# Waits by bank and by part, reordered ScalarE and VectorE queues at two seams, and weight passes moved to GpSimd

**Profile.** How to read it: one execution, slowest core, us unless ns; L and a number is a source line. 1 busy time by engine, 2 the same in 40 slices (tenths; PEclk the granted TensorE clock), 3 DMA queues, 4 the chain that set the end, 5 groups by cost and what they waited for, 6 DMA issues and landing times. The chain is left out here.

```text
span 1443.4 us, 26942 instructions
## 1 busy us (share of the span) xinstructions
PE 1323.2 (92%) x9696; PEld 1226.7 (85%) x9696; DVE 1023.8 (71%) x1818; ACT 867.8 (60%) x1478; POOL 282.9 (20%) x169
## 2 busy tenths in 40 slices
PE   6999979999999999999579999999998976999897
PEld 5999979999999999999578988888887865888785
DVE  6500158888888888888553356679799878799982
ACT  4533267687768668667253346766777774666634
POOL 5400033262346226344300010001000000000000
PEclk9999989999999999999799999999999997999998
DMA  7334111142223115413745469669997965754301
GB/s 259 132 131 152 67 55 59 58 146 89 85 102 102 58 58 171 149 58 93 198 124 177 125 155 262 188 186 320 249 270 208 281 252 197 262 179 165 131 1 59
DMA packets 70400, 216.96 MB, mean 150 GB/s; under 512 B 6336, under 2 KB 7232, under 8 KB 65344
## 3 DMA queue, kind: packets, MB, share of 16 engines
q1 hardware_dynamic: 64640, 174.18, 33.6%
q0 software_dynamic: 5696, 41.95, 13.4%
HBM read 131.69 MB, written 84.41 MB: 150 GB/s over the span
## 5 line engine op out<-in xcount | busy, mean ns | idle before, releaser
L67 PE MATMUL bank<-xT_hT_woT_measT_hi,fold_then_intT_hi 128*128 x768 | 220.9, 288 | 9.2 <-DVE fold_then_intT_lo L926 6.3
L68 PE MATMUL bank<-xT_hT_woT_measT_lo,fold_then_intT_hi 128*128 x768 | 218.4, 284 | 0.0
L69 PE MATMUL bank<-xT_hT_woT_measT_hi,fold_then_intT_lo 128*128 x768 | 218.3, 284 | 0.0
L67 PE MATMUL bank<-q_then_out_parts,xT_hT_woT_measT_hi 128*128 128x256 f32 x480 | 140.8, 293 | 25.0 <-ACT attn_f_then_z L1284 24.4
L67 PE MATMUL bank<-fold_then_intT_hi,attn_hi 128*128 128x512 f32 x384 | 151.1, 394 | 10.6 <-DVE attn_lo L1451 10.6
L67 PEld LDWEIGHTS bank<-xT_hT_woT_measT_hi,fold_then_intT_hi 128*128 128x128 f32 x768 | 148.4, 193 | 13.1 <-issue 7.0
L68 PE MATMUL bank<-fold_then_intT_lo,attn_hi 128*128 128x512 f32 x384 | 150.5, 392 | 0.0
L69 PE MATMUL bank<-fold_then_intT_hi,attn_lo 128*128 128x512 f32 x384 | 150.4, 392 | 0.0
L68 PEld LDWEIGHTS bank<-xT_hT_woT_measT_lo,fold_then_intT_hi 128*128 128x128 f32 x768 | 148.6, 193 | 0.0
L69 PEld LDWEIGHTS bank<-xT_hT_woT_measT_hi,fold_then_intT_lo 128*128 128x128 f32 x768 | 148.5, 193 | 0.0
L68 PE MATMUL bank<-q_then_out_parts,xT_hT_woT_measT_hi 128*128 128x256 f32 x480 | 138.3, 288 | 0.0
(11 more groups left out here) (232 smaller groups left out, 3707.9 us busy)
## 6 DMA issues: line engine op xcount, KB each, us to landing
attended<-oT_split SPq DMA_DIRECT2D x17, 2048.0 KB, 7.2
q_then_out_parts<-attended POOLq DMA_DIRECT2D x60, 512.0 KB, 8.5
states<-z_out SPq DMA_DIRECT2D x32, 768.0 KB, 4.4
carry<-states SPq DMA_DIRECT2D x34, 512.0 KB, 5.3
folded_weights<-fold_out SPq DMA_DIRECT2D x32, 384.0 KB, 2.3
carry<-folded_weights SPq DMA_DIRECT2D x32, 384.0 KB, 4.2
_of_others_then_products<-states SPq DMA_DIRECT2D x34, 256.0 KB, 5.8
cosines_of_pairs<-cosines SPq DMA_DIRECT2D x34, 256.0 KB, 2.7
```

What stands on the lines that cost most here:

```text
L67: nc.tensor.matmul(out, lh, rh, start=first, stop=False)
L68: nc.tensor.matmul(out, lh, rl, start=False, stop=False)
L69: return nc.tensor.matmul(out, ll, rh, start=False, stop=last)
```

**Timings so far.**

| | before |
|---|---|
| median of 3 runs | 1445.81 us (1444.6 to 1446.04) |
| profiled execution: its own time, its span | 1445.26 us, 1443.4 us |
| TensorE matmul busy | 1323.2 us (92%) |
| VectorE busy | 1023.8 us (71%) |
| ScalarE busy | 867.8 us (60%) |
| GpSimd busy | 282.9 us (20%) |
| mean granted TensorE clock | 0.966 |

**Reference program.**

```python
sr, si = enc(x, er_*), enc(x, ei_*)          # gelu(layernorm(x W1^T + b1)) W2^T + b2, as (B, N, D)
q, k, v = projections of sr and si           # real and imaginary
ar, ai = complex q k^T                       # over the 4 states of a token, by head
w = softmax(sqrt(ar**2 + ai**2 + 1e-8) / sqrt(HD))
attn_r, attn_i = (w vr) Wo_r^T + bo_r, (w vi) Wo_i^T + bo_i
R = attn_r int_Wr[n]^T - attn_i int_Wi[n]^T  # for each state n
I = attn_r int_Wi[n]^T + attn_i int_Wr[n]^T
f = cos(phase between states i and j) * strength[i, j]
sup = sum over i, j of f * (R_j, I_j), divided by its norm
mr, mi = complex sup meas_M^T
out = gelu(layernorm(sqrt(mr**2 + mi**2) post_W^T + post_b))
```

**Change tried.** In the encoder, the wait for all eight `h_add`s before the folds becomes one wait for each of the first four banks. At the end of the attention stage VectorE expands both parts of the weights, one head after the other; GpSimd's expansion there goes, the int difference of state 0 goes to the head of VectorE's queue in the next stage, and six instead of five pieces of the output projection stand ahead of the last weighted sum. In the interaction stage the attention's high part waits for the one third of the product that read the old one, ScalarE's order changes, and GpSimd forms the differences of states 1 to 3 and the measure weights' low parts. Some lines only moved are left out below.

```diff
@@ encoder, TensorE
+                    if j < NFB:
+                        pe.wait_ge(s_add, TILES - NFB + j + 1)
                     pe.wait_ge(s_fout, folds_before(ri, c) + j + 1)
...
-            pe.wait_ge(s_add, TILES)
@@ attention stage, GpSimd, TensorE, VectorE
-            expand(STEPS)
...
-                pe.wait_ge(s_wThi, it + 1)
-                pe.wait_ge(s_wTlo, it + 1)
                 for j, (h, g2) in enumerate(OJ):
+                    if g2 == 0 and (last or h == 0):
+                        pe.wait_ge(s_wThi, it + 1 + h)
+                        pe.wait_ge(s_wTlo, it + 1 + h)
...
-            first_step(range(5))
-            weighted_sum(STEPS, 0, last_take)
-            first_step(range(5, len(WJ)))
+            first_step(range(6))
+            weighted_sum(STEPS, 0, last_take, last=True)
+            first_step(range(6, len(WJ)))
...
+            def expand_by_head(it):
+                dve.wait_ge(s_wtlo, it + 1)
+                for h in range(HC):
+                    a = slice(h * G, (h + 1) * G)
+                    for s, done_s in ((0, s_wThi), (1, s_wTlo)):
+                        nc.vector.tensor_tensor(wT[:, a, s].rearrange("p a (n t) -> p a n t", t=32),
+                                                f32(wt_[s][:, a]).unsqueeze(3).to_broadcast([P, G, N, 32]),
+                                                const.mask[:].unsqueeze(1).unsqueeze(1).to_broadcast([P, G, N, 32]),
+                                                ALU.mult).then_inc(done_s, 1)
...
-            expand(STEPS)
-            int_difference()
+            expand_by_head(STEPS)
@@ interaction stage, GpSimd
+            def int_differences(n):
+                pool.wait_ge(s_rows, 16 * n)
+                for half in range(2):
+                    r0, r1 = [raw_halves(rows[:, ri])[half] for ri in range(RI)]
+                    op = nc.gpsimd.tensor_tensor(r1, r1, r0, ALU.subtract)
+                op.then_inc(s_dif, 1)
+
+            def meas_lo(j):
+                pool.wait_ge(s_mhi, j + 1)
+                raw, hi, lo = meas_piece(j)
+                nc.gpsimd.tensor_tensor(lo, raw, f32(hi), ALU.subtract).then_inc(s_mlo, 1)
...
+                if s % NQ == 3 and s // NQ < N - 1:
+                    int_differences(s // NQ + 1)
...
+            for j in range(len(MJ)):
+                meas_lo(j)
@@ interaction stage, TensorE
-                    pe.wait_ge(s_ahi0, s * n_a + j - ZB + 1)
+                    pe.wait_ge(s_ahi0, 2 * (j + 1) if s == 1 and j < ZB else s * n_a + j - ZB + 1)
@@ interaction stage, ScalarE
-                at_least(act, s_zf, n_z * s)
+                at_least(act, s_zf, n_z * (s - 1) + 3 * (TT - 1) + Z_ORDER.index(part) + 1 if s else 0)
...
-                if 1 <= s:
+                if s < 2:
+                    for j in range(n_a):
+                        attn(s, j)
+                        if s == 1:
+                            beside = ((int_hi, 0), (int_hi, 1), (attn_hi, 0), (int_hi, 2), (int_hi, 3), (attn_hi, 1), (attn_hi, 2), (int_hi, 4))
+                            f, arg = beside[j]
+                            f(0, arg)
+                    if s == 1:
+                        int_hi(0, 5)
+                else:
                     attn_hi(s - 1, 0)
...
+                    for j in range(2, n_a):
+                        attn(s, j)
+                        if j == 2:
+                            squares(s - 2, 1)
+                        if j == 3:
+                            inverse_squares(s - 2, 0)
+                        if j in (4, 5):
+                            attn_hi(s - 1, j - 3)
+                        if turning(s) and j >= 4:
+                            int_hi(n, j - 2)
...
-                if 1 <= s:
+                if 1 <= s < STEPS - 1:
                     k1(s - 1, 0)
...
                     squares(s - 1, 0)
...
                     k1(s - 1, 1)
+                    if turning(s + 1):
+                        int_hi((s + 1) // NQ, 0)
+                        int_hi((s + 1) // NQ, 1)
                     logs(s - 1, 0)
...
+                    attn(s + 1, 0)
                     root_inverses(s - 1, 0)
...
+                    attn(s + 1, 1)
+            s = STEPS - 1
+            k1(s - 1, 0)
+            meas_hi(0)
+            meas_hi(1)
+            attn_hi(s, 0)
+            squares(s - 1, 0)
+            k1(s - 1, 1)
+            attn_hi(s, 1)
+            logs(s - 1, 0)
+            attn_hi(s, 2)
+            late_step(0)
...
@@ interaction stage, VectorE
-            def int_differences(n):
-                dve.wait_ge(s_rows, 16 * n)
-                nc.vector.tensor_tensor(rows[:, 1], rows[:, 1], rows[:, 0], ALU.subtract).then_inc(s_dif, 1)
+            def first_int_differences():
+                dve.wait_ge(*raw_in(0))
+                r = raw_of(0)
+                nc.vector.tensor_tensor(r[:, 1], r[:, 1], r[:, 0], ALU.subtract).then_inc(s_dif, 1)
...
                     if s == STEPS - 1:
-                        meas_lo(0)
-                        meas_lo(1)
+                        attn_lo(s, 0)
                     products(s - 1, 0, True)
             s = STEPS
-            meas_lo(2)
+            attn_lo(s - 1, 1)
+            attn_lo(s - 1, 2)
             first_late_mag2()
-            attn_lo(s - 1, 0)
             state(s - 2, 1)
-            attn_lo(s - 1, 1)
             mag2(s - 2, 1)
-            attn_lo(s - 1, 2)
-            meas_lo(3)
```

More of the change, by code:

```diff
@@ L425, in _ @@
                     proj_lo(0, 0)
-                elif t > 4:
+                elif t == 5 or t == 6:
                     h_stats(t - 5)
@@ L429, in _ @@
             nc.vector.tensor_tensor(b2T[:, :, 1], b2, f32(b2T[:, :, 0]), ALU.subtract).then_inc(s_b2, 1)
-            for t in range(3, TILES):
+            for t in range(2, TILES):
                 h_stats(t)
@@ L677, in _, with weighted_sum @@
             seam.load_out(pool, o_dram, 1)
-            expand(STEPS)
         @block.tensor
         def _(pe):
-            def weighted_sum(it, j0, take):
-                pe.wait_ge(s_wThi, it + 1)
-                pe.wait_ge(s_wTlo, it + 1)
+            def weighted_sum(it, j0, take, last=False):
                 for j, (h, g2) in enumerate(OJ):
+                    if g2 == 0 and (last or h == 0):
+                        pe.wait_ge(s_wThi, it + 1 + h)
+                        pe.wait_ge(s_wTlo, it + 1 + h)
                     ps = take(j0 + j)
@@ L1057, in stage_interact @@
         s_rows = sem("int_raw_in")
+        raw_in = lambda n: (s_rows, 16 * n) if n else (seam.s_int, 16)
         s_thi, s_tlo = sem("int_hi"), sem("int_lo")
@@ L1080, in stage_interact @@
         step_of = lambda s: (s // NQ, s % NQ)
-        turning = lambda s: s == 0 or s > NQ and s % NQ == 1
+        turning = lambda s: s % NQ == 1
         def int_piece(n, j):
@@ L1266, in int_hi @@
                 w, half = TJ[j]
+                act.wait_ge(*raw_in(n))
                 if n:
-                    act.wait_ge(s_rows, 16 * n)
                     act.wait_ge(s_zf, (NQ * n - 1) * n_z + 3 * (TT - 1) + Z_ORDER.index(w) + 1)
@@ L1367, in _ @@
                 n, q = step_of(s)
-                if 1 <= s:
-                    attn_hi(s - 1, 0)
[L1370 to L1387, removed]
+                if s < 2:
[8 more added lines that the diff above has]
+                else:
+                    attn_hi(s - 1, 0)
+                    for j in range(2, n_a):
[8 more added lines that the diff above has]
+                            int_hi(n, j - 2)
                     logs(s - 2, 1)
@@ L1390, in _ @@
                     inverse_squares(s - 2, 1)
-                if 1 <= s:
+                if 1 <= s < STEPS - 1:
                     k1(s - 1, 0)
-                    if s == STEPS - 1:
-                        meas_hi(0)
-                        meas_hi(1)
                     squares(s - 1, 0)
-                    if s == STEPS - 1:
-                        meas_hi(2)
                     k1(s - 1, 1)
+                    if turning(s + 1):
+                        int_hi((s + 1) // NQ, 0)
+                        int_hi((s + 1) // NQ, 1)
                     logs(s - 1, 0)
-                    if s == STEPS - 1:
-                        late_step(0)
+                    attn(s + 1, 0)
                     root_inverses(s - 1, 0)
-                    if s == STEPS - 1:
-                        late_step(1)
+                    attn(s + 1, 1)
[10 more added lines that the diff above has]
+            late_step(0)
+            root_inverses(s - 1, 0)
+            late_step(1)
             s = STEPS
-            for nth in range(3):
-                attn_hi(s - 1, nth)
             squares(s - 2, 1)
@@ L1411, in _ @@
             late_step(2)
+            meas_hi(2)
             meas_hi(3)
@@ L1505, in cosines @@
                     nc.vector.tensor_tensor(cos[:, b], other_z[:, place(j0 + b), 0], inv[:, b], ALU.mult).then_inc(s_c, 1)
[L1507 to L1510, removed]
```

(21 more changed lines are left out.)

**Forecast.** The prediction took TensorE to bound the kernel nearly everywhere the change acts, so its idle time counts: 3.4 + 6.8 + 5 + 8 + 6.5 + 2 = 31.7 us, less about 2 us, gives 1416 us, between 1402 and 1431.

**After the run.** Change in run time: +0.39%.

| | before | changed |
|---|---|---|
| median of 4 runs | 1445.41 us (1444.6 to 1446.04) | 1451.76 us (1448.42 to 1454.29) |
| profiled execution: its own time, its span | 1445.26 us, 1443.4 us | 1448.42 us, 1446.6 us |
| TensorE, VectorE, ScalarE, GpSimd busy | 1323.2, 1023.8, 867.8, 282.9 us | 1325.1, 1032.5, 866.2, 308.2 us |

By the medians the changed kernel is slower by 6.4 us. The ratio to the kernel before, estimated over the runs and not the quotient of the two medians, is 1.0039, with a 95% interval of 1.0028 to 1.0051. The four times of the changed kernel spread over 5.9 us and those of the kernel before over 1.4 us; fifteen later runs of the kernel before spread over 8.0 us (1443.52 to 1451.55), so this says nothing of the change. The profiled execution of the changed kernel was its fastest.

The account below looks back on a forecast made before the run.

Parts of the forecast that it names:

- The seam: Between attention and interaction stage: TensorE's idle time shrinks, 3.4 us by VectorE's expansion and 6.8 us by moving the int difference.
- VectorE's expansion by head: End of the attention stage: two half passes of about 1.15 us let TensorE's last weighted sum start near 702.9, 3.4 us.
- the int difference moved on: End of the attention stage: the difference goes to the next stage, so TensorE's 6.76 us wait for eviction adds goes, 6.8 us.
- the opening of the interaction stage: TensorE idles 6.34 us there behind ScalarE's splits; evictions come first and the splits interleave, 5 us.
- the encoder: Its one wait of 2.35 us goes, counted as 2 us.
- Two evictions ahead of the inverse roots and the attention split by parts: Interaction stage: recovers about half of TensorE's 16.9 us of waits for attention evictions, with some clock, 8 us.
- The way to the other side: Interaction stage: inverse roots delayed behind two evictions reach TensorE, 5.6 us in each of six steps, 34 us; slower: chance 0.03.
- The last product: End of the interaction stage: of 10.6 us of low-part waits, 7.4 us before this product, 6.5 us is recovered.
- its tail: VectorE's tail: about 2 us taken off the summed gains.
- GpSimd's passes, forecast to free VectorE: Behind the last product: moving three 2.29 us differences and four half passes to GpSimd frees the nearly full VectorE.

**Why the prediction was wrong.**

The kernel took 1451.8 us where 1416 was forecast, and 1402 to 1431 as its range; it was forecast faster and is slower by 6.4 us.

**Main cause.** The new order puts two evictions of the next attention product at the head of ScalarE's work, ahead of the first attention split and the squares of the step. ScalarE works in order, so it stands idle until TensorE has filled those banks (4.24 us in one of the middle steps), with the inverse roots and the split behind it, which need nothing of those banks. Put alone into the kernel with the old order (everything else of the change kept), the two evictions took it from 1433.8 to 1451.9 us, 18.1 us. With the old order back the changed kernel takes 1433.8 us, 17.9 us less, and is 0.8% faster than before. The second cause is GpSimd's passes: without them the changed kernel takes 1447.7 us (4.1 us less, with ranges that overlap), and the one with the old order 1426.9 us (7.0 us less, with ranges apart).

**The seam: right in its mechanism, and in size within the spread.** Forecast were 3.4 us for VectorE's expansion by head, 6.8 us for the int difference moved on, 5 us at the opening of the interaction stage and 2 us in the encoder, 17.2 us in all. Measured at the first state sum: 16.5 us, and 13.5 to 18.5 us over the profiles of the seven kernels with this seam. With the seams, the encoder and the end of the stage kept and the rest undone, the kernel took 1426.9 us, 18.7 us less than before. The encoder gave 2.7 us at the start of the folds. The attention stage ended 13.6 us earlier (VectorE's first instruction of the next stage at 713.39 instead of 726.97 us), so that its own part is 10.9 us against 10.2 forecast. The opening gave 2.9 us of 5: TensorE still waited 4.02 us for ScalarE there, instead of 6.34 us.

**Two evictions ahead of the inverse roots and the attention split by parts, forecast to recover 8 us: the step that failed.** It read TensorE's 16.9 us of waits for evictions as time that an earlier eviction gives back. The wait did fall, to 11.2 us. But from TensorE's third attention product to its last int product the changed kernel took 420.4 us instead of 404.0, and the granted clock there, which was to rise, fell from 0.99 to 0.97. The forecast priced only the wait that was removed and not what now stood behind a wait of ScalarE's own. The split and the squares feed VectorE's low parts, its magnitudes, and through the store and the queue of loads the other states. TensorE's wait for the low parts rose from 10.6 to 20.2 us between 740 and 1200 us, and VectorE waited 22.7 us for transfers where it had waited for none. One of these waits, 8.03 us, went through ScalarE's logarithms to the eviction behind them and held TensorE for 5.45 us. With the old order and VectorE's passes back, and the split by parts kept, the same stretch took 399.1 us, 4.9 us less than before: the order is what turned a small gain into the loss.

**The way to the other side** was named as the inverse roots held by the two evictions, at 34 us. The place was right, the work held was another. Of the two evictions only one stands ahead of the inverse roots and the other behind them, and with the inverse roots put ahead of both the kernel took 1456.4 us, no better. The order cost 18 us and not 34. That the 1449 us named for this way lie near the 1451.8 measured is luck: it took 34 us off a sum that still held 14.5 us of gains (8 + 6.5) which did not come.

**The last product, forecast to give 6.5 us: nothing.** The 7.44 us wait for its low parts went, and the wait for the measuring stage's first input grew from 12.2 to 21.8 us. From the start of that product to VectorE's first pass on that input it was 55.6 us instead of 52.9, and 54.0 us with GpSimd's passes back on VectorE. VectorE ends that stage, and TensorE, done earlier, only waits longer. The prediction named the nearly full VectorE as a reason for the gain and took 2 us off for its tail; in the traces that tail takes the whole gain. No kernel had the new order of the stage's end alone.

**GpSimd's passes, forecast to free VectorE.** They took 11.8 us of work off VectorE and stretched its other passes by 18 us: two passes that take 1.29 us took 5.69 us beside a GpSimd pass. The Trainium skill says as much ("SBUF — State Buffer", section "Who interferes with whom"): a VectorE instruction with two SBUF inputs contends with a GpSimd instruction that reads SBUF, and the one that comes second waits. The trace agrees that they contend, and in the kernel before it agrees on the order too: there VectorE's expansion began at 700.43 us and kept its 2.28 us, while GpSimd's, begun at 700.60 us, took 5.61 us where another took 3.65 us. On the order it disagrees once in the changed kernel, as far as GpSimd's recorded starts can be trusted: VectorE's pass recorded from 873.88 us took 5.78 us (0.69 us elsewhere), while GpSimd's two, recorded from 874.31 us, kept 4.79 us.

**What is not separated.** In the pair of kernels that differ by 18.1 us, the inverse squares and the second and third split move behind later evictions together with the two early ones. With squares and inverse squares moved forward again behind the evictions the time stayed at 1451.4 us, which speaks against their places, but no kernel had the evictions ahead and the splits at their old instants. No kernel took the two evictions out of the changed kernel and left the rest of its order either: that they are its cause too is inferred from the same cost, 18.1 and 17.9 us, and the two kernels lose it at partly different steps. How much of the changed kernel's loss is the late loads is open. The split by parts was not tried alone.

**What to carry to other kernels.**

Before an instruction is moved forward in an in-order queue, look at when its input is ready: if that is later than the work it overtakes, all that work waits with it, and that can cost more than the wait it removes elsewhere, as it did here. Count a removed wait as time only if the engine that ends the stage is the one that waited. A pass given to GpSimd cost VectorE nothing here where VectorE was idle or added from PSUM beside it, and up to 5.1 us elsewhere; read the durations of VectorE's passes next to it, not just the sum that was taken off.

**What the runs showed of the hardware.**

- A GpSimd pass with two SBUF inputs holds VectorE's passes with two SBUF inputs: 1.29 us became 5.69 us, 1.22 became 3.41 us and 0.69 became 2.90 us. The third int difference on GpSimd itself took 10.26 us instead of 4.79 us. In the kernels without these passes none of VectorE's passes in the interaction stage was over 0.5 us longer than its like. An addition with one input in PSUM was not stretched: beside the first int difference (4.79 us from 760.31) the one at 763.74 us kept its 0.69 us.
- The loads of other states took longer from issue to landing in the changed kernel: the median from issue to landing of those of 512 KB was 5.5 us before and 13.5 us in the changed kernel (both from 940 to 1010 us, which is not quite the same work, as the changed kernel is some 15 us ahead there). Both moved 216.96 MB over the span. In that stretch the attention's outputs and 2 MB of int weights are loaded too; that it is their overlap which makes the others late was not tried by itself.
- Behind a wait of 5.45 us TensorE's granted clock was 0.50 for 4.2 us (changed kernel, from 1154.3 us), and behind one of 1.93 us it was 0.53 for 3.3 us (old order with the two evictions ahead, from 840.7 us).
